# The last gate behind all up products of expert tile 1, and the final tables in two parts

## The edit

The gate of the last row tile is issued behind all 48 up products of tile 1, not between their halves. The last ranking product (`passed`) stands after four chunks of tile 2's up products, not two. The final tables on VectorE are cut in two: experts, bases and the number of tiles in use stay where they were and signal `tables_rdy`; codes and store counts are computed at tile 2, behind the results of tile 1, and signal `codes_rdy`, for which TensorE's code load and GpSimd's first table-driven scatter wait. At the end SyncE reads both store counts before its two last waits, with one hold behind them.

```diff
--- before.py
+++ after.py
@@ -288,8 +288,8 @@
 
         zi = sb("zi", [P, 2, NH], i32)
 
-        early_done, early_seen, early_rdy, tables_rdy = [
-            sem(s) for s in ("early_done", "early_seen", "early_rdy", "tables_rdy")]
+        early_done, early_seen, early_rdy, tables_rdy, codes_rdy = [
+            sem(s) for s in ("early_done", "early_seen", "early_rdy", "tables_rdy", "codes_rdy")]
         total_done, tstep, pads_known, b1_done, b1_rdy, pad_st = [
             sem(s) for s in ("total_done", "tstep", "pads_known", "b1_done", "b1_rdy", "pad_st")]
         xT_ld = [sem(f"xT_ld{i}") for i in range(2)]
@@ -448,11 +448,11 @@
                 tiles(sp, tile, all_there)
 
                 used = sp.value_load(used_i[0:1, 0:1], min_val=LEAST, max_val=TILES)
+                landed = [sp.value_load(zcount[0:1, bass.ds(used + (1 - s), 1)], min_val=16 * NH,
+                                        max_val=16 * NH * (TILES // 2 + 1)) for s in range(2)]
                 for s in range(2):
-                    landed = sp.value_load(zcount[0:1, bass.ds(used + (1 - s), 1)], min_val=16 * NH,
-                                           max_val=16 * NH * (TILES // 2 + 1))
-                    sp.wait_ge(z_st[s], landed)
-                    hold(sp)
+                    sp.wait_ge(z_st[s], landed[s])
+                hold(sp)
 
 
             @block.scalar
@@ -690,7 +690,7 @@
                         need(pool, z_st[1 - s], 16 * NH * ((t + 1) // 2))
                     else:
                         if isinstance(t, int):
-                            pool.wait_ge(tables_rdy, 1)
+                            pool.wait_ge(codes_rdy, 1)
                         landed = pool.value_load(zneed[0:1, bass.ds(t, 1)], min_val=16 * NH,
                                                  max_val=16 * NH * (TILES // 2 + 1))
                         pool.wait_ge(z_st[1 - s], landed)
@@ -811,10 +811,14 @@
                                                          ALU.add))
                 step(dve, nc.vector.tensor_scalar(e_f[:, EARLY:TILES], raw, float(E - 1), None, ALU.min))
                 step(dve, nc.vector.tensor_copy(e_i[:, EARLY:TILES], e_f[:, EARLY:TILES]))
-                step(dve, nc.vector.tensor_scalar(used_i, cum[:, E - 1:E], float(EARLY), None, ALU.add))
-
-
-
+                nc.vector.tensor_scalar(used_i, cum[:, E - 1:E], float(EARLY), None, ALU.add).then_inc(tables_rdy, 1)
+
+            def code_tables(dve):
+
+                dve.wait_ge(tables_rdy, 1)
+                rest = TILES - EARLY
+                ge, gw = cmp_t[:, 0:rest, :], cmp_w[:, 0:rest, :]
+                start = start_t[:, 0:rest]
                 step(dve, nc.vector.tensor_copy(counts_all[:, 0:E], total[:, :]))
                 step(dve, nc.vector.tensor_tensor(apart, counts_all[:, 1:E + 1], counts_all[:, 0:E], ALU.subtract))
                 step(dve, nc.vector.tensor_tensor(gw, ge, over(apart, (P, rest, E), "p (z e) -> p z e"), ALU.mult))
@@ -830,7 +834,7 @@
                                                   ALU.not_equal))
                 dve.wait_ge(zcount_set, 1)
                 nc.vector.scalar_tensor_tensor(zneed[:, 1:TILES], differs[:, 1:TILES], float(16 * NH),
-                                               zcount[:, 0:TILES - 1], ALU.mult, ALU.add).then_inc(tables_rdy, 1)
+                                               zcount[:, 0:TILES - 1], ALU.mult, ALU.add).then_inc(codes_rdy, 1)
 
 
             @block.vector
@@ -1054,6 +1058,8 @@
                             .then_inc(tstep, 1)
                         steps[0] += 1
                         slot_tables(dve)
+                    if isinstance(t, int) and t == 2:
+                        code_tables(dve)
                     with have(t) as u:
                         weights(u, s)
                     if isinstance(t, int) and t == 0:
@@ -1181,7 +1187,7 @@
                     if isinstance(t, int) and t < EARLY:
                         return pe.value_load(e_i[0:1, t:t + 1], min_val=0, max_val=E - 1)
                     if isinstance(t, int):
-                        pe.wait_ge(tables_rdy, 1)
+                        pe.wait_ge(codes_rdy, 1)
                     return pe.value_load(code[0:1, bass.ds(t, 1)], min_val=0, max_val=2 * E - 1)
 
                 def in_halves(t, v, product):
@@ -1237,9 +1243,8 @@
                     v = load_code(t)
                     if isinstance(t, int) and t == 0:
                         w = load_code(1)
-                        up(1, 1, 0, w, range(KH // 2))
+                        up(1, 1, 0, w)
                         gate(NT - 1)
-                        up(1, 1, 0, w, range(KH // 2, KH))
                         pe.wait_ge(x1b, NT)
                         down(0, 0, v, range(1))
                         rank(NT - 1, 1)
@@ -1247,9 +1252,9 @@
                         return
                     if isinstance(t, int) and t == 1:
                         w = load_code(2)
-                        up(2, 0, 1, w, range(2))
+                        up(2, 0, 1, w, range(4))
                         passed(NT - 1, 1).then_inc(total_done, 1)
-                        up(2, 0, 1, w, range(2, KH))
+                        up(2, 0, 1, w, range(4, KH))
                     else:
                         with have(t + 1) as u:
                             up(u, 1 - s, q + s, load_code(u))
```

## What the kernel has to compute

```python
def reference(x, adj, W, W1, b1, W2, b2, Wg, bg):     # x (3327, 256), adj (3327, 3327), f32
    x = x + adj @ (layernorm(x) * W)
    n = layernorm(x)
    top_scores, top_ix = top_k(n @ Wg + bg, 2)        # 8 experts, 2 of them for each row
    weights = softmax(top_scores)
    h = relu(n @ W1[e] + b1[e])                       # W1 (8, 256, 1024)
    y = h @ W2[e] + b2[e]                             # W2 (8, 1024, 256)
    return x + sum(y[top_ix] * weights)
```

## Baseline

| what | value |
|---|---|
| time, median of 3 runs | 657.01 us |
| time of the profiled execution | 657.44 us |
| its span | 655.7 us |
| granted TensorE clock, mean | 0.993 |
| PE busy | 619.2 us (94%) |
| DVE busy | 457.3 us (70%) |
| ACT / POOL busy | 309.0 / 286.5 us |
| SyncE waits for pad stores (the only wait of line 323, 345 to 385 us) | 5.6 us |
| SyncE waits for VectorE's `which` (line 996), same stretch | 4.6 us |
| transposed load of a tile's rows (line 416), median from issue to landing | 3.2 us |

### One profiled run, no edit

One profiled execution on the slowest core, in us unless ns is written; L12 is line 12 of the kernel. 1 busy time (PEld: TensorE's weight loads), 2 busy tenths in 40 slices (PEclk: granted clock), 3 DMA queues, 4 the chain that ended last, 5 costly groups with the idle time before them and its releaser, 6 DMA issues.

```text
span 655.7 us, 18923 instructions
## 1 busy us (share of the span) xinstructions
PE 619.2 (94%) x5366; PEld 512.6 (78%) x5367; DVE 457.3 (70%) x1295; ACT 309.0 (47%) x562; POOL 286.5 (44%) x301
## 2 busy tenths in 40 slices
PE   1699999999999999999999999999999999999894
PEld 1588999999999999999986767777777777776672
DVE  4857667676676766768778878676677676776771
ACT  3757677676776743343432444333243333433331
POOL 3665555655556623122133333434344434344333
PEclk9899999999999999999999999999999999999998
DMA  8579788787887846457226465435345344355432
GB/s 283 165 246 347 274 274 302 270 300 255 291 281 265 302 167 226 175 180 207 74 69 154 99 85 80 69 51 79 55 67 81 56 64 64 57 83 72 67 48 32
DMA packets 84205, 103.55 MB, mean 158 GB/s; under 512 B 46093, under 2 KB 76363, under 8 KB 80843
## 3 DMA queue, kind: packets, MB, share of 16 engines
q1 hardware_dynamic: 71834, 84.72, 42.4%
q0 software_dynamic: 12064, 17.18, 14.7%
q10 hardware_dynamic: 272, 1.20, 0.6%
HBM read 74.36 MB, written 22.71 MB: 148 GB/s over the span
## 4 chain that ended last, share of the span: by engine, by line
PE 85%; DVE 6%; DMA 4%; issue 2%; ACT 2%; POOL 0%; DVEq 0%; SPq 0%; POOLq 0%; ACTq 0%
PE acc L1109 31%; PE tp L1214 22%; PE acc L1229 14%; PE tp L1094 10%; PE acc L1231 7%; DMA adj_in<-in_adj_dram 2%; DMA w2s<-in_x_dram 1%; DVE wst L847 1%; PE small L1121 1%; DVE adj_in L1008 1%; DVE hid L1015 1%; ACT w2s L475 1%; PE small L1131 1%; DMA out_dram<-adj_in,zi 1%; ACT hid L481 0%
## 5 line engine op out<-in xcount | busy, mean ns | idle before, releaser
L1109 PE MATMUL acc<-hid,adjT 128*128 128x256 f16 x2028 | 249.5, 274 | 0.0
L1109 PEld LDWEIGHTS acc<-hid,adjT 128*128 128x128 f16 x2028 | 195.9, 98 | 22.2
L1214 PE MATMUL tp<-adj_in,w1s 128*128 128x256 f16 (+1 forms) x1488 | 161.7, 265 | 3.7 <-issue 2.3
L1214 PEld LDWEIGHTS tp<-adj_in,w1s 128*128 x1488 | 137.8, 98 | 27.0 <-issue 6.7
L1229 PE MATMUL acc<-w2s,hid 128*128 x456 | 149.9, 379 | 1.6 <-issue 1.1
L882 DVE SCALAR_TENSOR_TENSOR adjT<-tp,adjT 128x640 f16<-128x640 f32 (+1 forms) x156 | 114.2, 733 | 38.1 <-ACT adjT L496 34.7
L700 POOL DMA_INDIRECT out_dram<-adj_in,zi x62 | 98.1, 1582 | 93.7 <-ACT adj_in L560 81.2
L496 ACT ACTIVATE adjT<-tp 128x640 f16<-128x640 f32 (+1 forms) x156 | 98.2, 630 | 73.7 <-PE tp L1094 73.1
L1231 PE MATMUL acc<-w2s,hid 128*128 x456 | 124.3, 273 | 0.0
L1094 PE MATMUL tp<-ident,adj_in 128*128 128x128 f32 x676 | 101.4, 277 | 20.0 <-DMA adj_in<-in_adj_dram 12.1
L546 ACT ACTIVATE hid<-adj_in 128x512 f16<-128x512 f32 x124 | 76.2, 628 | 80.0 <-DVE adj_in L1008 79.7
(11 more groups left out here) (148 smaller groups left out, 423.2 us busy)
## 6 DMA issues: line engine op xcount, KB each, us to landing
adj_in<-in_adj_dram SPq DMA_DIRECT2D x24, 1663.5 KB, 9.1
wst<-in_L_ffn_W_dram SPq DMA_DIRECT2D x32, 512.0 KB, 4.3
adj_in<-in_L_ffn_b_dram SPq DMA_DIRECT2D x31, 128.0 KB, 3.6
out_dram<-xin SPq DMA_DIRECT2D x26, 128.0 KB, 3.4
xin<-in_x_dram SPq DMA_DIRECT2D x25, 128.0 KB
x_rows<-w1s POOLq DMA_DIRECT2D x7, 260.0 KB, 5.1
adj_in<-in_adj_dram SPq DMA_DIRECT2D x1, 1455.6 KB, 8.1
x_rows<-x_rows ACTq DMA_DIRECT2D x4, 260.0 KB, 6.0
```

What stands on the lines that cost most here:

```text
L1109: last = nc.tensor.matmul(acc[s][:, 0, :], adjT[:, g % NBUF, av, b * P:(b + 1) * P], hid[:, blk, hv, :], start=(blk == 0 and n == 0), stop ...
L1214: last = nc.tensor.matmul(h_ps[c // 2][:, c % 2, slots], w, xT[:, s, xv, k, slots], start=(k == 0 and n == 0), stop=(k == KD - 1 and n == 2))
```

## Measured

Run time stayed within half a per cent, up by 0.15%.

The changed kernel took 657.84 us, the kernel before 657.23 us (medians of 20 runs each): ratio 1.0015, 95% interval 1.0008 to 1.0022. Forecast were 656.0 us. A repetition on another chip gave 658.82 against 657.08 us, ratio 1.0025 (1.0014 to 1.0036). The change is a small loss. Its executions also spread more: 656.58 to 659.76 us, against 656.47 to 657.89 us before.

The account below looks back on a forecast made before the run. TensorE, nearly always busy, was taken as the bound, with time won only in its gaps. 657.0 less 0.4 (tile 4 earlier) less 0.6 (end) gave 656.0 us, 8 times in 10 between 655.0 and 657.1.

Parts of the forecast that it names:

- The gap at the gate: TensorE's 1.47 us wait for VectorE at the last row tile's gate, to be filled by 24 products of expert tile 1 taking 2.79 us.
- VectorE's biases of tile 2: Before tile 3's products: with 2.33 us of tables moved behind them, biases come 1.3 us earlier, tile 3 starting at about 360.2.
- Tile 4's rows: Load ending a SyncE chain behind delayed VectorE work: rows come at 371.6, so tile 4 starts only about 0.4 us earlier.
- its last term: From the issue of the load of tile 4's rows to its landing: 3.2 us, so rows come at 371.6.
- The term before it: SyncE chain of tile 1's marks, pad stores and their landing: load of tile 4's rows moves from 367.36 to about 368.4.
- The end: SyncE's two last waits, passed at 652.8 and 653.5: with both counts read ahead, the second follows at once, 0.6 us won.
- The way to the other side: Pads and transposed load land a microsecond or more later; tile 4's wait costs about 2 us, 658.4 us; slower 0.06.

## Afterwards

### Why the prediction was wrong

The changed kernel took 657.84 us against 657.23 (ratio 1.0015, 1.0008 to 1.0022), where 656.0 us were forecast. The main cause: the gate of the last row tile, moved behind 24 more products, delays by about 1 us a chain of SyncE and DMA work (the stores of pad rows, their landing, and the load of expert tile 4's rows), the load itself takes 0.8 to 1.1 us longer than before, and TensorE now stands still for these rows, 1.73 us in one trace and 2.38 us in a second. That takes back the 1.55 us won before it, and 0.3 to 1.0 us more. With the gate and the last ranking product put back and the tables left in two parts, the kernel took 657.03 us, against 658.82 us for the changed kernel on the same chip.

- The gap at the gate is filled. Right: TensorE's idle time of 1.47 us before the gate is 0. The gate runs 1.0 us later, as forecast.
- VectorE's biases of tile 2, and with them tile 3's products, come 1.3 us earlier. Right in kind, 1.55 us in size, counted from the first up product of tile 0. The codes computed at tile 2 do not hold anything up: with the tables split and the gate left in its old place the kernel took 657.03 against 657.08 us.
- Tile 4's rows are at the end of a chain that the gate delays, so most of the 1.3 us is lost again, and 0.4 us is kept. The path was right, and the step that failed is its last term, the 3.2 us from the load's issue to its landing, taken over unchanged. In the kernel before this load did land after 3.3 us, right behind the same pad stores. In the changed kernel it took 4.38 and 4.07 us. There GpSimd's scatter-add of tile 1's results starts 0.9 us ahead of the load, where it had started 0.4 us behind it, and their packets share the DMA engines. That this overlap is the reason is argued from the traces, and no run tested it alone. The term before it, the wait for the pads, was taken as a constant and the load's issue as 1.0 us later. The wait varied (5.7, 6.2 and 7.1 us in traces of the changed kernel, the last with idle products added on TensorE), and the issue came 0.5 us later in one trace and 1.4 us in the other. With 3.3 us to landing, tile 4 would have started 0.7 us earlier than before in the first trace and 0.2 us later in the second (an estimate from these numbers). It started 0.3 and 1.0 us later.
- What shows that TensorE's wait hangs on the pad stores: with half the bytes in them, in both kernels, SyncE sees the pads landed 2.0 us earlier in the changed kernel, the load lands after 3.2 us, and the pause is gone. Tile 4 then starts 1.25 us earlier with the change than without. The times point the same way (661.08 against 662.35 us, both with some 6 us added in the first stage by the same edit), but with five executions each they are not clear of the noise. The gate alone moved, with the tables whole, gives 659.73 against 657.08 us.
- The end: 0.6 us from SyncE's two last waits. Wrong, it was nothing. The prediction read the last wait at 653.5 as the end of the program, but the span ended at 655.7, with GpSimd's drain of 5.25 us that had begun at 650.2. In the changed kernel SyncE is done by 652.2, and GpSimd's drain ends at 654.7, again 5.1 us behind its last scatter.
- The way to the other side that the prediction named (the pads and the load land later than the median) is the one that came, and at about its price: TensorE waited 1.73 and 2.38 us where about 2 us were named, and the kernel was 0.6 and, on the second chip, 1.7 us slower where 1.4 us were named. It had been given a small chance.

Summed up with what was measured: 1.55 us won up to tile 3, 1.9 to 2.5 us lost between tile 3 and tile 4, 0.0 at the end gives 0.3 to 1.0 us slower (the ends of the spans, counted from tile 0, are 0.1 and 0.8 us later). Measured were 0.6 us, and 1.7 us in the repetition. In the repetition's trace another 0.6 us lies in the first stage, which the change does not touch and which moves by as much from trace to trace. The clock may have a part. A mean granted clock of 0.991 or less was found in 9 of the changed kernel's 32 executions (659.3 to 660.6 us), in 6 of the 10 with the gate moved alone, and in none of the 33 of the kernel before on the repetition's chip nor of the 12 with the gate put back. With the gate moved alone the fall was seen: 3.62 us idle, then 48 products in 8.10 us instead of 5.40. In the changed kernel it was only argued. Its executions above 0.991 alone still have medians 0.5 and 1.5 us over the kernel before, and sixteen idle products put into the pause left no execution under 0.992 and did not make the kernel faster (658.90 us), so the clock is at most a part.

### What to carry to other kernels

Work moved later on a busy engine moves all that hangs on its result, also on engines that look idle: follow the delayed result through the DMA queues to the next place where the busy engine needs it, and compare the slack there with the gain. The landing time of a load holds only for the traffic that it met: when a change moves a load against another engine's transfers, look which transfers it will now share the DMA engines with, and allow for a landing as long as the longest ones in the trace. And before a wait near the end is counted as a gain, look which engine's last instruction ends the span.

### What the runs showed of the hardware

- GpSimd's drain at the end of the program took 5.1 to 5.3 us in all traces, behind its last scatter with addition, whatever SyncE had already waited for: in the kernel before SyncE saw that scatter's landing at 652.8, and the drain ended at 655.4.
- The transposed load of tile 4's rows, issued 2 us after the last pad store was seen landed, landed 3.3 us after its issue in the kernel before and 4.1 to 4.4 us in the four traces in which GpSimd's scatter-add of tile 1's results had started 0.7 to 0.9 us ahead of it. Halving the bytes of the eight pad stores shortened SyncE's wait for them from 5.6 us to 3.3 us in the kernel before, and from 5.7 or 6.2 us to 3.6 us in the changed one.
- In an idle time of 3.62 us, from 358.7 to 362.3 us of the span, TensorE's granted clock went down to 0.50 (1.2 GHz). It was at 1.00 again from 368, and the 48 products behind the idle time took 8.10 us instead of 5.40. Behind pauses of 1.73 and 2.38 us the clock stayed at 1.00, in the two traces taken.
